# The last feed-forward's float32 products as three float32r products each, block by block

**Trace summary.** How to read it: one execution, slowest core, us unless ns; L and a number is a source line. 1 busy time by engine, 2 the same in 40 slices (tenths; PEclk the granted TensorE clock), 3 DMA queues, 4 the chain that set the end, 5 groups by cost and what they waited for, 6 DMA issues and landing times. The chain is left out here.

```text
span 2045.3 us, 30020 instructions
## 1 busy us (share of the span) xinstructions
PE 1817.9 (89%) x11120; PEld 866.5 (42%) x11120; DVE 1185.0 (58%) x2004; ACT 810.8 (40%) x1022; POOL 474.1 (23%) x851
## 2 busy tenths in 40 slices
PE   6978888888889897999888888888885999999998
PEld 3544444444434453444444444444332444444443
DVE  5588888888825454555888888888196321010111
ACT  3106666666674342110266666666632011111000
POOL 3312222221222212423122221222264410000000
PEclk9969999999999898999699999999987999999999
DMA  8341332233100000247043455332241300000000
GB/s 301 127 109 26 49 50 37 41 49 50 27 2 0 0 1 31 103 118 190 2 58 51 57 64 65 50 51 33 92 131 41 82 19 11 0 21 0 21 0 21
DMA packets 57864, 111.63 MB, mean 55 GB/s; under 512 B 19687, under 2 KB 20727, under 8 KB 57224
## 3 DMA queue, kind: packets, MB, share of 16 engines
q1 hardware_dynamic: 54104, 98.81, 23.7%
q0 software_dynamic: 2048, 9.51, 1.6%
q10 hardware_dynamic: 1584, 1.57, 0.2%
HBM read 77.36 MB, written 32.51 MB: 54 GB/s over the span
## 5 line engine op out<-in xcount | busy, mean ns | idle before, releaser
L819 ACT ACTIVATE att_probs<-banks 128x1024 f32<-128x1024 f32 x576 | 567.7, 1025 | 371.3 <-PE banks L724 371.3
L861 DVE TENSOR_REDUCE att_chunk_max<-banks 128x2 f32<-128x1024 f32 (+2 forms) x640 | 626.5, 1008 | 125.0 <-PE banks L714 74.4
L704 PE MATMUL banks<-att_k_stack,att_q_stack 48*128 48x512 f32 (+3 forms) x1536 | 318.7, 425 | 102.6 <-ACT att_probs L819 84.4
L661 POOL TENSOR_SCALAR_AFFINE_SELECT att_probs<-att_probs 128x256 f32<-128x256 f32 x512 | 199.9, 409 | 732.3 <-ACT att_probs L819 723.1
L746 PE MATMUL banks<-att_probs,att_v_unit 128*17 128x512 f32 (+3 forms) x3072 | 305.3, 492 | 7.5 <-ACT att_probs L819 3.4
L1469 PE MATMUL banks<-ffn_xT,w_gate_up 128*128 128x512 f32 (+1 forms) x704 | 304.4, 595 | 0.7 <-ACT ffn_xT L233 0.7
L724 PE MATMUL banks<-att_q_stack,att_k_stack 50*128 50x512 f32 (+3 forms) x1536 | 279.2, 405 | 16.1 <-DVE att_chunk_max L861 13.1
L704 PEld LDWEIGHTS banks<-att_k_stack,att_q_stack 48*128 48x128 f32 x1536 | 154.1, 197 | 180.2 <-ACT att_probs L819 144.9
L724 PEld LDWEIGHTS banks<-att_q_stack,att_k_stack 50*128 50x128 f32 x1536 | 129.7, 187 | 233.7 <-issue 102.2
L1469 PEld LDWEIGHTS banks<-ffn_xT,w_gate_up 128*128 128x128 f32 (+1 forms) x704 | 132.6, 188 | 171.5 <-issue 170.4
L438 PE MATMUL banks<-proj_xT,w_front 128*128 128x512 f32 x416 | 188.2, 606 | 5.8 <-ACT proj_xT L233 5.8
(11 more groups left out here) (124 smaller groups left out, 1692.2 us busy)
## 6 DMA issues: line engine op xcount, KB each, us to landing
att_q_stack<-q_parts SPq DMA_DIRECT2D x192, 128.0 KB, 4.8
q_parts<-proj_parts SPq DMA_DIRECT2D x32, 512.0 KB, 3.4
att_k_stack<-k_parts SPq DMA_DIRECT2D x96, 128.0 KB, 6.3
k_parts<-proj_parts SPq DMA_DIRECT2D x20, 512.0 KB, 2.7
att_k_stack<-k_parts SPq DMA_DIRECT2D x96, 64.0 KB, 4.5
gate_up_room<-in_qweight_gu SPq DMA_DIRECT2D x8, 688.0 KB, 5.4
x<-in_x SPq DMA_DIRECT2D x4, 1024.0 KB, 10.9
out<-x SPq DMA_DIRECT2D x16, 256.0 KB, 2.0
```

Source lines behind the costliest of these rows:

```text
L661: pool.affine_select(out=block, in_=block, compare_op=ALU.is_ge, fill=0.0, base=0, pattern=[[0, 2], [1, P]], channel_multiplier=-1).then_i ...
L704: mm = nc.tensor.matmul(banks[:, e, at:at + b - a], q_stack[slot][rows, p, qt * P:(qt + 1) * P], k_stack[slot][rows, p % KP, a:b], start=T ...
L819: nc.scalar.activation(probs[(c * NS + s) % PROB_SETS][p][:, :, :], ring[(begin + pos) % RING][:, :, :], ACT.Exp, scale=1 / HD ** 0.5).the ...
L861: r = nc.vector.reduce_max(tile[:, 2 * p:2 * p + 2, to:to + 1], banks[:, :, at:at + b - a], AX.X)
```

**Old kernel.**

| what | value |
|---|---|
| time before, median of 3 runs | 2048.43 us (2046.14 to 2048.92) |
| profiled execution, its own time | 2047.02 us |
| its span | 2045.3 us |
| TensorE busy (PE) | 1817.9 us, 89% |
| VectorE busy (DVE) | 1185.0 us, 58% |
| ScalarE busy (ACT) | 810.8 us, 40% |
| GpSimd busy (POOL) | 474.1 us, 23% |
| mean granted TensorE clock | 0.962 |

**Task.**

```python
w_gu = _dequant(qweight_gu, qzeros_gu, scales_gu, g_idx_gu)      # 512 x 2752
inter = jnp.einsum('bsh,hf->bsf', x, w_gu)
gate, up = (inter[..., :INTER], inter[..., INTER:])              # INTER = 1376
h = jax.nn.silu(gate) * up
w_d = _dequant(qweight_down, qzeros_down, scales_down, g_idx_down)  # 1376 x 512
return jnp.einsum('bsf,fh->bsh', h, w_d)
```

**Patch.**

`ffn_gptq` is rewritten. Each float32 operand a is split into a high half (ScalarE copies it into a float32r tile) and a low half (VectorE takes a minus the high half, again as float32r), and each product a b is made as high high + high low + low high, three float32r matmuls into the same bank. The splits of the weights are made anew for each block f and each chunk, two blocks ahead for gate_up. The gate and up banks are now one each (two each before), and the freed banks hold the sums of all four row tiles of a chunk. The down products of block n - 1 run behind the up products of block n, so the down sums grow block by block, and the four row tiles of a chunk are finished together. The transposes of the next chunk move into the middle of a chunk. The layer's earlier tiles are freed first to make room, and the dequantizer's buffers get a room of their own. The core of the diff:

```diff
         @block.scalar
         def _(act):
+            def w_high(n):
+                f = n % NFT
+                if n >= 2:
+                    act.wait_ge(up_ready, n - 1)
+                nc.scalar.activation(wh[n % 2][:, :, :, 0:ftile(f)], both[:, :, :, f * P:f * P + ftile(f)], ACT.Copy).then_inc(wh_ready, 1)
+
+            def down_high(n):
+                f = n % NFT
+                if n < NFT:
+                    act.wait_ge(gptq["scaled"], n + 1)
+                if n >= 2:
+                    wait_down(act, n - 2)
+                nc.scalar.activation(dh[n % 2][0:ftile(f), :], wd[0:ftile(f), f, :], ACT.Copy).then_inc(dh_ready, 1)
...
+            for n in range(N):
+                c, f = divmod(n, NFT)
+                act.wait_ge(gate_ready, n + 1)
+                if n >= 2:
+                    act.wait_ge(hl_ready, n - 1)
+                nc.scalar.activation(hidden[n % 2][0:ftile(f), :], gate_bank[0:ftile(f), :], ACT.Silu).then_inc(silu_ready, 1)
+                down_high(n)
+                if n + 2 < N:
+                    w_high(n + 2)
+                act.wait_ge(h_ready, n + 1)
+                if n >= 2:
+                    wait_down(act, n - 2)
+                nc.scalar.activation(hh[n % 2][0:ftile(f), :], hidden[n % 2][0:ftile(f), :], ACT.Copy).then_inc(hh_ready, 1)
+                if f == 0 and c > 0:
                     for t in range(TPC):
+                        act_tail_normalize(k, act, tail, c - 1, t)
+                if c + 1 < NCH and 2 <= f < 2 + TPC:
+                    normalize(c + 1, f - 2)
+                if c + 1 < NCH and 5 <= f < 5 + TPC:
+                    high_columns(c + 1, f - 5)
...
         @block.tensor
         def _(pe):
...
+            def products(bank, n, g):
+                c, f = divmod(n, NFT)
+                rows = ftile(f)
+                for kt in range(KT):
+                    for i, (weight, column) in enumerate(((wh, xh), (wh, xl), (wl, xh))):
+                        mm = nc.tensor.matmul(bank[0:rows, :], weight[n % 2][:, kt, g, 0:rows], column[c % 2][:, kt, :],
+                                              start=(kt == 0 and i == 0), stop=(kt == KT - 1 and i == 2))
+                return mm
+
+            def down(n):
+                c, f = divmod(n, NFT)
+                rows = slice(0, ftile(f))
+                pe.wait_ge(hl_ready, n + 1)
+                pe.wait_ge(dl_ready, n + 1)
+                for t in range(TPC):
+                    if f == 0:
+                        tail_free(pe, tail, "normalized", c, t)
+                    at = slice(t * P, (t + 1) * P)
+                    for i, (column, weight) in enumerate(((hh, dh), (hh, dl), (hl, dh))):
+                        mm = nc.tensor.matmul(tail["banks"][t][:, :], column[n % 2][rows, at], weight[n % 2][rows, :],
+                                              start=(f == 0 and i == 0), stop=(f == NFT - 1 and i == 2))
+                    if f == NFT - 1:
+                        mm.then_inc(tail["y_ready"], 1)
+                if f < NFT - 1:
+                    mm.then_inc(down_done, 1)
+
             for t in range(TPC):
+                turn(0, t)
+            for n in range(N):
+                c, f = divmod(n, NFT)
+                pe.wait_ge(wl_ready, n + 1)
+                if f == 0:
+                    pe.wait_ge(low_made, (c + 1) * TPC)
+                if n > 0:
+                    pe.wait_ge(silu_ready, n)
+                products(gate_bank, n, 0).then_inc(gate_ready, 1)
+                if n > 0:
+                    pe.wait_ge(h_ready, n)
+                products(up_bank, n, 1).then_inc(up_ready, 1)
+                if n > 0:
+                    down(n - 1)
+                if c + 1 < NCH and 4 <= f < 4 + TPC:
+                    turn(c + 1, f - 4)
+            down(N - 1)

         @block.vector
         def _(dve):
+            def w_low(n):
+                f = n % NFT
+                dve.wait_ge(wh_ready, n + 1)
+                nc.vector.tensor_tensor(wl[n % 2][:, :, :, 0:ftile(f)], both[:, :, :, f * P:f * P + ftile(f)],
+                                        wh[n % 2][:, :, :, 0:ftile(f)].bitcast(F32), ALU.subtract).then_inc(wl_ready, 1)
...
             dve_row_statistics(k, dve, s)
+            w_low(0)
+            for t in range(2):
+                low_columns(0, t)
+            w_low(1)
+            for t in range(2, TPC):
+                low_columns(0, t)
             gptq["groups"](dve)
+            gptq["unpack"](dve, 0)
+            for n in range(N):
+                c, f = divmod(n, NFT)
+                down_low(n)
+                if f == 1 and c > 0:
+                    for t in range(TPC):
+                        dve_tail_add(k, dve, tail, c - 1, t, False)
+                dve.wait_ge(up_ready, n + 1)
+                dve.wait_ge(silu_ready, n + 1)
+                nc.vector.tensor_tensor(hidden[n % 2][0:ftile(f), :], up_bank[0:ftile(f), :], hidden[n % 2][0:ftile(f), :], ALU.mult
+                                        ).then_inc(h_ready, 1)
+                if f == 0 and c > 0:
+                    for t in range(TPC):
+                        dve_tail_statistics(k, dve, tail, c - 1, t)
+                if n + 2 < N:
+                    w_low(n + 2)
+                dve.wait_ge(hh_ready, n + 1)
+                nc.vector.tensor_tensor(hl[n % 2][0:ftile(f), :], hidden[n % 2][0:ftile(f), :], hh[n % 2][0:ftile(f), :].bitcast(F32),
+                                        ALU.subtract).then_inc(hl_ready, 1)
+                if n + 1 < NFT:
+                    gptq["unpack"](dve, n + 1)
+                if c + 1 < NCH and 5 <= f < 5 + TPC:
+                    low_columns(c + 1, f - 5)
```

More of the change, by code:

```diff
@@ L62 @@
 GATE_UP_ROOM = 1 + 3 * KT + 3 * INTER + 2 * INTER // NIBBLES
+DOWN_ROOM = 1 + 3 * NFT + 3 * HID + HID // NIBBLES
 def ftile(f):
@@ L1373, in unpack, with ffn_gptq @@
                                        op0=ALU.subtract, op1=ALU.subtract).then_inc(diff_ready, 1)
-    return dict(steps=len(steps), load=load, gather_first=gather_first, rescale=rescale, unpacked=unpacked, groups=groups, unpack=unpack)
-def ffn_gptq(k, wgu, wd, gptq, reuse):
+    return dict(steps=len(steps), scaled=scaled, load=load, gather_first=gather_first, rescale=rescale, unpacked=unpacked, groups=groups, unpack=unpack)
+def ffn_gptq(k, wgu, wd, gptq):
     nc = k.nc
+    N = NCH * NFT
@@ L1383, in ffn_gptq @@
     with ExitStack() as ctx:
-        sb = lambda n, s: ctx.enter_context(nc.sbuf_tensor(f"ffn1_{n}", s, F32))
+        sb = lambda n, s, d=F32: ctx.enter_context(nc.sbuf_tensor(f"ffn1_{n}", s, d))
         sem = lambda n: ctx.enter_context(nc.semaphore(f"ffn1_{n}"))
         s = row_statistics(k, ctx, "ffn1")
[L1387 to L1390, removed]
+        rows = [sb(f"rows{t}", [P, HID]) for t in range(TPC)]
@@ new lines, in ffn_gptq @@
+        tail = row_tail(k, ctx, "ffn1", k.bank[4:8])
+        xh = [sb(f"x_high{i}", [P, KT, CH], F32R) for i in range(2)]
+        xl = [sb(f"x_low{i}", [P, KT, CH], F32R) for i in range(2)]
+        wh = [sb(f"w_high{i}", [P, KT, 2, P], F32R) for i in range(2)]
+        wl = [sb(f"w_low{i}", [P, KT, 2, P], F32R) for i in range(2)]
+        hidden = [sb(f"hidden{i}", [P, CH]) for i in range(2)]
+        hh, hl, dh, dl = ([sb(f"{n}{i}", [P, CH], F32R) for i in range(2)] for n in ("h_high", "h_low", "down_high", "down_low"))
@@ L1391, in ffn_gptq @@
+        both = wgu[:, :, :].rearrange("p a (g n) -> p a g n", g=2)
+        made, turned, high_copied, low_made = sem("rows_made"), sem("rows_turned"), sem("columns_high"), sem("columns_low")
+        wh_ready, wl_ready = sem("w_high_ready"), sem("w_low_ready")
+        dh_ready, dl_ready = sem("down_high_ready"), sem("down_low_ready")
         gate_ready, up_ready, silu_ready, h_ready = sem("gate_ready"), sem("up_ready"), sem("silu_ready"), sem("h_ready")
+        hh_ready, hl_ready, down_done = sem("h_high_ready"), sem("h_low_ready"), sem("down_done")
@@ L1392, in ffn_gptq, with wait_down @@
         sent = sem("out_sent")
-        gate_bank, up_bank = k.bank[2:4], k.bank[4:6]
+        turn_bank, gate_bank, up_bank = k.bank[0:2], k.bank[2], k.bank[3]
         block = ctx.enter_context(nc.Block())
-        def same_buffer(n, f):
-            return n - 1 if f >= 2 else n - NFT + max(range(f, NFT, 2)) - f + 1
+        def wait_down(eng, n):
+            c, f = divmod(n, NFT)
+            if f == NFT - 1:
+                eng.wait_ge(tail["y_ready"], (c + 1) * TPC)
+            else:
+                eng.wait_ge(down_done, c * (NFT - 1) + f + 1)
@@ L1400, in _, with columns_at @@
+        def columns_at(c, t):
+            return slice(t * P, (t + 1) * P)
         @block.sync
@@ L1402, in _ @@
             gptq["load"](sp)
-            rows = k.out.rearrange("b (t p) h -> p (b t) h", p=P)
-            with sp.Fori(0, NT) as n:
+            out = k.out.rearrange("b (t p) h -> p (b t) h", p=P)
+            for n in range(NT):
                 sp.wait_ge(tail["added"], n + 1)
```

(98 more changed lines are left out.)

**Estimate beforehand.** TensorE was taken as the bound, so matmul passes set the stage's time. A 115 us gain from the products, less some 21 us for exposed splitting, left 94 us: about 1954 us, predicted as 1955 us, range 1930 to 1992 us.

**Effect.** New time over old: 0.955, so faster.

| what | before | after |
|---|---|---|
| time, median of 4 runs each | 2047.9 us (2046.14 to 2048.92) | 1957.12 us (1954.0 to 1959.89) |
| ratio to before, 95% interval | | 0.955 (0.9535 to 0.9565) |
| span of the profiled execution | 2045.3 us | 1953.7 us |
| TensorE busy | 1817.9 us | 1723.3 us |
| VectorE busy | 1185.0 us | 1301.4 us |

The kernel became 4.5% faster: about 91 us, and 91.6 us by the spans. VectorE and ScalarE took on some 208 us of work (116.4 and 91.5), while TensorE's busy time fell by 94.6 us.

A forecast was written before the change was run, and what follows sets the result against it.

The forecast's parts named there:

- The gain of the products: Last feed-forward, TensorE: 528 float32 products at 0.88 us become 1,584 float32r matmuls at 0.22 us, 348 us, gaining 115 us.
- The cost of the splits: Last feed-forward: splitting on ScalarE and VectorE is mostly off the path; exposed parts give back some 21 us.
- 7 us for the first chunk: First chunk: unpacking, GpSimd's 1.27 us rescale and both splits form a ring of about 8 us, costing about 7 us.
- 5 us for the three chunk borders: Chunk borders: all four row tiles end together and their tails hold ScalarE, costing about 5 us in all.
- 5 us for the first down block: Stage start: the first down block is unpacked, rescaled and split before the first hidden block is made, about 5 us.
- 4 us at the end: End of the stage: four tails instead of one, costing about 4 us.
- The way to the other side: Short matmuls' weight loads not hidden: 0.34 us each, products 539 us, kernel 2145 us; slower had chance 0.11.

**Why the prediction was right, and where its terms were off.**

**The main cause.** The change makes TensorE's passes fewer, and TensorE was the limit. In the last feed-forward it was busy all the time before and is after (80.00 of 80 us); its work for one block of 128 hidden columns fell from 10.30 us (24 float32 records of 0.429 us) to 8.16 us (36 float32r matmuls of 0.2267 us), and 44 blocks make 94 us. With the new order kept and every split still made, but float32 products put back, the kernel took 2045.37 us, 0.9995 of the kernel before (0.9984 to 1.0007): the interleaving of down and gate_up products and the exposed cost of the splits cancel, and the gain that is measured is the float32r products'. The Trainium skill, on the page "FP8 and Floating Point Precision", section "TensorE Precision Notes", says that true float32 takes four passes through the array, the products of two high and two low parts. The trace agrees: a float32 product took 2 x 0.429 = 0.86 us, four times 0.215 us, and the change drops the pass of low with low.

**The forecast** was 1955 us within 1930 to 1992 us; 1957.12 us came. The mechanism held: a product of four passes becomes one of three, off TensorE's path the splits cost little. But that the sum came within 2 us is luck: two terms were too large by similar amounts in opposite directions, and a third, of 6 us for the new order, was not in it.

**The gain of the products was taken too large.** It was said that records of 0.44 us would become three matmuls of 0.22 us for each two, 115 us in all. The 0.44 us was busy time divided by records; the pace from one start to the next was 0.429 us, which makes 453 us of the 463 us. And a float32r matmul of 512 columns was not 0.22 but 0.2267 us: 359 us for 348. The products were worth 94 us, 21 us less than forecast. What makes it more than half a float32 record is a fixed part: with the gate and up matmuls halved to 256 columns, each took 0.12 us, and the 24 more matmuls of a block added 0.013 us each. So splitting a float32 product into three short matmuls gains a quarter of the passes and gives back, by estimate, about 1,584 x 0.013 = 21 us for that part.

**The cost of the splits was taken too large, too.** Some 21 us were to be given back.
- 7 us for the first chunk, because unpacking, rescaling and splitting the down weights form a ring of about 8 us (each step waits for the one before, the next block's unpacking for the last), close to TensorE's pace. The ring is 7.14 us and TensorE's block 8.16 us, and once the second block's up products had begun TensorE waited no more: here the ring cost nothing while it was shorter than the block. With one of the three products left out the block fell to 5.44 us, and then the ring set the pace: VectorE's split of the down weights came every 7.13 us, and TensorE waited for the hidden block. Of 120 us of matmuls left out only 91 us came off (1865.77 us).
- 5 us for the three chunk borders, where four tails hold ScalarE. TensorE doesn't wait there at all: the tails run behind the next block's products, each row tile's sum was free when it was wanted. They are felt only with the shorter block: with one of the three products left out TensorE waited about 9 us for the hidden blocks around the three borders.
- 5 us for the first down block, which must be unpacked, rescaled and split before the first hidden block is made. It cost 1.1 us, as the first up products of the second block wait for the hidden block; until then TensorE had the second block's gate products to do. The forecast did not name another 2.5 us ahead of the first product. Some 1.5 us of them are the low halves of the input, made behind the high ones (TensorE's two waits there are 1.4 and 1.5 us, where the kernel before had two of 0.7 us). The other 1.0 us is one of GpSimd's shifts ahead of the normalization: it took 1.16 us instead of 0.19, running beside VectorE's first split of weights and ending 0.05 us after it. That the split held it up was not tested.
- 4 us at the end. From the last product to the end of the span it takes 9.7 us instead of 7.3 us, 2.4 us more, as four tails follow it and not one.

Together about 6 us instead of 21.

**The new order was put at nothing.** With float32 products in the new order the stretch from the first product to the last took 460.8 us instead of 466.8: 6.0 us less, 3.6 us of it idle time of TensorE, mostly its waits ahead of the down products. The products then took it to 368.8 us, 92.0 us less, a wait of 1.1 us included. With the 2.5 us at the start, the 2.4 us at the end and a stage that began 1.5 us later in this execution the account closes: 92.0 + 6.0 - 2.5 - 2.4 - 1.5 = 91.6 us.

**The way to the other side** was that the weight load of each short matmul is not hidden, as pairs of matmuls in attention, 0.34 us ahead of the next work, seemed to suggest: 2145 us. It did not happen, and not by a narrow margin: matmuls of half the columns ran at 0.12 us with weight loads shown as 0.19 us long, each starting with the matmul ahead. The 0.34 us belongs to the first matmuls behind a wait or another kind of work: in the changed kernel, too, the first one behind a wait starts 0.33 us ahead of the next (at 1586.55 and 1586.88 us), and the following ones 0.23 us apart. Attention's other pair, right behind matmuls of 512 columns like its own and 0.24 us ahead of the next work, was the better witness.

**What to carry to other kernels.**

Where TensorE is full and its granted clock is at its top, count passes, and count them at the pace of consecutive starts, not at busy time over records. A float32 product made of three float32r products is worth somewhat less than the quarter that the passes promise, since each matmul has a fixed part (0.013 us here, on 0.214 us for the columns). Price work added to the other engines as a ring beside TensorE's block: it was free while it was shorter (7.14 against 8.16 us) and set the pace once it was longer (7.13 against 5.44 us), so a next cut of TensorE's work in this stage will not pay in full: with a third of the matmuls left out 91 of 120 us came off.

**What the runs showed of the hardware.**

- A float32r matmul of 512 columns has a pace of 0.2267 us, one of 256 columns 0.12 us, and a float32 record, half of a float32 product, 0.429 us, all at a granted clock of 1.00.
- Weight loads shown as 0.19 us long started every 0.12 us, each together with the preceding matmul on the same 128 rows, and held nothing up. The Trainium skill, page "TensorE: Matmul & The Clock Gate", section "Back-to-back issue gap", gives 2.5 ns over the columns for an isolated matmul of 512 columns (about 216 ns) and about 131 ns in a sustained stream. The sustained stream here ran at 227 ns, so for these float32r matmuls the measurement decides.
- The splits' traffic did not slow TensorE: 24 matmuls took 5.44 us in the first chunk, where VectorE and GpSimd also dequantize, and 5.44 us in the last.
